# The FFN of a batch spread in chunks over the attention steps, with one tile's scaling and the Wo split moved

### Which function is being tuned?

```python
mod = (_silu(c) @ wmod).reshape(4, 6, 1, -1)
sa, ca, ga, sb, cb, gb = (mod[:, k] for k in range(6))
ga, gb = (... for each: sign(g) * max(|g|, 0.25))
h = _layernorm(x) * (1 + ca) + sa
# attention: q, k, v of h with biases, rope on q and k, causal softmax over 512 keys,
# context, merged heads @ Wo.T + bo
x = x + ga * attention(h)
h = _layernorm(x) * (1 + cb) + sb
# FFN
f = square(relu(h @ ternary(W_fc).T))          # 1024 hidden features
f = f * rsqrt(mean(square(f)) + eps)
x = x + gb * (f @ ternary(W_proj).T)
```

### Which lines change?

The FFN of batches 0 to 2 is no longer a stage: from the quad after the second norm on, a part of it is done in each of ten steps of three quads (chunk s is made in step s of twelve, split in step s+1, the products with W_proj come in halves in steps 4, 5, 8 and 9 in banks of `t_bank`, and the root mean square in step 9); the finish of the output follows in the next batch's product with Wo. The clipped chunk goes into `ffn_h` and is squared there in place. The widest of the four score tiles (128x512) is scaled by ScalarE instead of VectorE, at the head of its step; the factor 1024 moves from that scaling to the splitting of the turned probabilities. Wo is loaded in four parts and split in eight pieces of two heads, in steps 12 to 19, in place of two halves in the first quad; the effective bias moves from the first quad into the first product with Wo. Each piece of the first norms of batches 1 to 3 is done one step later. The last batch's FFN stays a stage of its own, with four places for split chunks instead of three.

```diff
+        scratch = sb("scratch", [P, 4, S], F32)
+        stage_wo = [scratch[:, 2 * k:2 * k + 2].rearrange("p s n -> p (s n)").rearrange("p (h n) -> p h n", h=J) for k in range(2)]
+        ffn_h = x_in
+        ffn_acc, ffn_rr = scratch[:, 0], scratch[:, 1]
+        ffn_sq, spare = scratch[:, 2], scratch[:, 3]
...
+        def pieces(norm, early=None):
+
+            return [(early, 3) if early else None] + [(norm, k) if norm else None for k in range(3)]
+
         def schedule(eng, quad, out_product, norm_step, ffn, unrolled=False):
-
 
 
             for q in range(3):
                 quad(q, 0, q * J, q * J - J, Uses(LN_USES + (q > 0) * (FIRST_USES + (q - 1) * (QUAD_USES + LN_USES)), int(q > 0)),
-                     norm=first_norm(q + 1), first=q == 0)
-            def batch(b, u, turns):
+                     norms=pieces(first_norm(q + 1), first_norm(q) if q else None), first=q == 0)
+
+            def batch(b, u, bank, head, turns, early=None):
                 g = b * QUADS + QUADS
-                quad(g - 1, b, 3 * J, 2 * J, Uses(u, 1))
-                quad(g, b + 1, 0, H - J, Uses(u + QUAD_USES, 1))
-                out_product(b, Uses(u + 2 * QUAD_USES, 1))
-                u = u + turns
-                quad(g + 1, b + 1, J, 0, Uses(u + 2 * QUAD_USES, 1), norm=second_norm(b))
-                ffn(b, Uses(u + (3 * QUAD_USES + LN_USES), 1))
-                quad(g + 2, b + 1, 2 * J, J, Uses(u + (3 * QUAD_USES + LN_USES + FC + MS_USES), 1))
-
-            batch(0, LOOP_BASE, PIECES)
+                quad(g - 1, b, 3 * J, 2 * J, Uses(u, bank), norms=pieces(None, early), ffn=(1, b - 1) if head else None)
+                quad(g, b + 1, 0, H - J, Uses(u + (QUAD_USES + head * PART_USES[1]), bank), ffn=(2, b - 1) if head else None)
+                u, bank = u + (2 * QUAD_USES + head * HEAD_USES), bank
+                out_product(b, Uses(u, bank))
+                u, bank = u + turns, (bank + turns) % 2
+                quad(g + 1, b + 1, J, 0, Uses(u, bank), norms=[(second_norm(b), k) for k in range(J)])
+                quad(g + 2, b + 1, 2 * J, J, Uses(u + (QUAD_USES + LN_USES), bank), ffn=(0, b))
+
+            batch(0, LOOP_BASE, LOOP_BASE % 2, 0, TURN_USES, first_norm(3))
...
             b, g = B - 1, B * QUADS
-            u = b * BATCH_USES + LOOP_BASE + PIECES
-            quad(g - 1, b, 3 * J, 2 * J, Uses(u, 1))
-            quad(g, B, 0, H - J, Uses(u + QUAD_USES, 1), drain=True)
+            u = (b - 1) * BATCH_USES + SECOND_BASE
+            quad(g - 1, b, 3 * J, 2 * J, Uses(u, bank), ffn=(1, b - 1))
+            quad(g, B, 0, H - J, Uses(u + QUAD_USES + PART_USES[1], bank), drain=True, ffn=(2, b - 1))
...
+        def part_step(ffn, j):
+
+            return 3 * J if ffn is None else ffn[0] * J + j
+
+        def chunk_made(s):
+
+            return s < FC
+
+        def chunk_split(s):
+
+            return 0 < s <= FC
+
+        def y_part(s):
+
+            return {J: (0, 0), J + 1: (0, 1), 2 * J: (1, 0), 2 * J + 1: (1, 1)}.get(s)
+
+        def mean_square(s):
+
+            return s == 2 * J + 1
...
+        WO_HEADS = 2
+
+        def wo_piece(g, j):
+
+            return (g - 3) * J + j if isinstance(g, int) and g in (3, 4) else None
+
...
-            def load_wo(half):
-                if half == 0:
-                    sp.wait_ge(w_hi, 3)
-                    sp.wait_ge(w_lo, 3)
-                heads = slice(half * H // 2, (half + 1) * H // 2)
-                sp.dma_start(stage_wo[:, heads], woT[heads].rearrange("h p n -> p h n")).then_inc(wo_loaded[half], 16)
+            def load_wo(part):
+                if part >= 2:
+                    sp.wait_ge(wo_lo, 2 * (part - 1))
+                sp.dma_start(stage_wo[part % 2], woT[part * J:(part + 1) * J].rearrange("h p n -> p h n"))\
+                    .then_inc(wo_loaded[part % 2], 16)
...
+                    s = part_step(ffn, j)
+                    if chunk_split(s) and s > 1:
+                        add_squares(s - 1, ffn[1], ffn_sq)
+
+            def add_squares(c, b, square):
+
+                pool.wait_ge(f_squared, b * FC + (c + 1))
+                if c > 1:
+                    pool.wait_ge(f_summed, b * (FC - 1) + (c - 1))
+                nc.gpsimd.tensor_tensor(ffn_acc, ffn_acc, square, ALU.add).then_inc(f_summed, 1)
...
+                if not (isinstance(b, int) and b == 0):
+                    pool.wait_ge(f_rrms, b)
+                    finish_y(pool, nc.gpsimd, b - 1, range(DC))
...
-                nc.scalar.activation(pT_split[:, (j + 1) % 2, 0, t_cols(use)], bank[:, 0:t_width(use)], ACT.Copy).then_inc(pT_hi, 1)
+                nc.scalar.activation(pT_split[:, (j + 1) % 2, 0, t_cols(use)], bank[:, 0:t_width(use)], ACT.Copy,
+                                     scale=P_SCALE).then_inc(pT_hi, 1)
...
+                    s = part_step(ffn, j)
+                    if normalise:
+                        scale_wide(n, 1 - j % 2)
...
+                    if chunk_split(s):
+                        hidden_high(s - 1, ffn[1], hid_split[s - 1])
...
+                    if norms[j]:
+                        norm_step(norms[j][1], norms[j][0], uses)
+                    piece = wo_piece(g, j)
+                    if piece is not None:
+                        act.wait_ge(wo_loaded[piece // 2 % 2], 16 * (piece // 4 + 1))
+                        nc.scalar.activation(wo_split[:, 0, wo_heads(piece)], wo_staged(piece), ACT.Copy,
                                              scale=WO_SCALE).then_inc(wo_hi, 1)
-                if first:
-                    add_bias()
-
-            def add_bias():
-
-                act.wait_ge(ctx_free, 1)
+                    if chunk_split(s):
+                        square_hidden(s - 1, ffn[1], ffn_sq if s > 1 else ffn_acc)
+                    if chunk_made(s):
+                        uses.next()
+                    if y_part(s):
+                        uses.next()
+                    if mean_square(s):
+                        root_mean_square(ffn[1], uses)
+
+            def scale_wide(n, slot):
+
+                act.wait_ge(rcp_done, n - 2)
+                o, w = S_OFF[WIDE], P * (WIDE + 1)
+                nc.scalar.activation(prob[:, slot, o:o + w], s_flat[:, o:o + w], ACT.Copy,
+                                     scale=row_rcp[:, slot, WIDE:WIDE + 1]).then_inc(wide_done, 1)
+
+            def hidden_high(c, b, to):
+
+                nc.scalar.activation(ffn_h[:, c % 2], ffn_h[:, c % 2], ACT.Square).then_inc(f_act, 1)
+                act.wait_ge(f_act, b * FC + (c + 1))
+                nc.scalar.activation(to[:, 0], ffn_h[:, c % 2], ACT.Copy).then_inc(f_hi, 1)
+
+            def square_hidden(c, b, to, slots=1):
+
+                if c > slots:
+                    act.wait_ge(f_summed, b * (FC - 1) + (c - slots))
+                nc.scalar.activation(to, ffn_h[:, c % 2], ACT.Square).then_inc(f_squared, 1)
+
...
-                for qt in S_TILES:
+                for qt in NARROW_TILES:
                     o, w = S_OFF[qt], P * (qt + 1)
                     nc.vector.tensor_scalar(prob[:, slot, o:o + w], s_flat[:, o:o + w],
-                                            row_rcp[:, slot, qt:qt + 1], P_SCALE, ALU.mult, ALU.mult).then_inc(prob_done, 1)
+                                            row_rcp[:, slot, qt:qt + 1], None, ALU.mult).then_inc(prob_done, 1)
 
             def turned_low(n, j, use, uses):
 
                 _, bank = uses.next()
                 dve.wait_ge(pT_hi, n * 3 + (use - 8))
                 hi, lo = (pT_split[:, (j + 1) % 2, t, t_cols(use)] for t in range(2))
-                nc.vector.tensor_tensor(lo, bank[:, 0:t_width(use)], hi, ALU.subtract).then_inc(t_free, 1)
+                nc.vector.scalar_tensor_tensor(out=lo, in0=bank[:, 0:t_width(use)], scalar=P_SCALE, in1=hi,
+                                               op0=ALU.mult, op1=ALU.subtract).then_inc(t_free, 1)
...
+                    if chunk_split(s):
+                        hidden_low(s - 1, ffn[1], hid_split[s - 1])
...
+                    piece = wo_piece(g, j)
+                    if piece is not None:
+                        dve.wait_ge(wo_hi, piece + 1)
+                        nc.vector.scalar_tensor_tensor(out=wo_split[:, 1, wo_heads(piece)], in0=wo_staged(piece),
+                                                       scalar=WO_SCALE, in1=wo_split[:, 0, wo_heads(piece)], op0=ALU.mult,
                                                        op1=ALU.subtract).then_inc(wo_lo, 1)
-                if first:
-                    sum_bias()
+                    if chunk_made(s):
+                        positive_part(s, ffn[1], uses)
+                    if y_part(s):
+                        take_y(*y_part(s), ffn[1], uses)
+                    if mean_square(s):
+                        take_mean_square(uses)
+
+            def positive_part(c, b, uses):
+
+                u, bank = uses.next()
+                dve.wait_ge(t_full, u + 1)
+                if c >= 2:
```

(123 more changed lines are left out.)

196 lines of the change are left out of this document (82 added, 114 removed).

### What did one profiled run look like?

The page is one execution under the profiler, slowest core; times in us unless marked ns, Lnnn a source line. Parts: engine busy times, 40 slices in busy tenths (PEclk is TensorE's granted clock), DMA queues, the critical chain, the costliest instruction groups (busy, mean ns, idle before and its releaser), DMA issues.

```text
span 888.4 us, 15914 instructions
## 1 busy us (share of the span) xinstructions
PE 765.3 (86%) x4808; PEld 459.5 (52%) x4808; DVE 667.1 (75%) x1231; ACT 566.9 (64%) x1285; POOL 560.6 (63%) x454
## 2 busy tenths in 40 slices
PE   7758787899969887999998887999998887998965
PEld 5335454566535534666645534666545534665522
DVE  4689989898788975898808866889818866985435
ACT  3557767677735775787806776777807666775335
POOL 1777687688625648888817559788807458884005
PEclk7769899999989998999999998999999998999988
DMA  8642332332202203232202203222202203321000
GB/s 285 172 112 58 93 78 62 92 73 53 68 24 48 48 1 95 52 70 60 62 1 49 48 1 95 63 60 66 56 1 48 48 1 95 70 50 25 1 1 24
DMA packets 31845, 53.52 MB, mean 60 GB/s; under 512 B 5264, under 2 KB 8336, under 8 KB 31760
## 3 DMA queue, kind: packets, MB, share of 16 engines
q1 hardware_dynamic: 31760, 52.48, 22.9%
HBM read 16.81 MB, written 2.10 MB: 21 GB/s over the span
## 4 chain that ended last, share of the span: by engine, by line
PE 51%; DVE 17%; issue 11%; POOL 10%; ACT 8%; DMA 2%; POOLq 0%; DVEq 0%; ACTq 0%; SPq 0%
PE q_bank L953 9%; PE k_bank L953 9%; PE ctx_bank L953 7%; PE s_bank L953 7%; PE t_bank L953 7%; PE t_bank L1013 7%; POOL rotated L471 3%; DVE prob L746 2%; POOL rotated L474 2%; DVE arena L720 2%; DVE pT_split L754 2%; DVE neg_max L760 2%; DMA x_in<-in_xT 2%; ACT arena L666 1%; ACT pT_split L559 1%
## 5 line engine op out<-in xcount | busy, mean ns | idle before, releaser
L474 POOL TENSOR_TENSOR rotated<-rotated,turned 128x512 f32<-128x512 f32 x128 | 172.3, 1346 | 10.0
L471 POOL TENSOR_TENSOR rotated<-swapped,cos_sin 128x512 f32<-128x512 f32 x128 | 166.4, 1300 | 9.7 <-DMA swapped<-biased 9.6
L559 ACT ACTIVATE pT_split<-t_bank 128x512 f16<-128x512 f32 (+1 forms) x192 | 94.4, 524 | 100.3 <-PE t_bank L1013 100.3
L1013 PE MATMUL t_bank<-ident,prob 128*128 128x128 f32 x640 | 97.4, 285 | 56.4 <-DVE prob L746 36.4
L488 POOL TENSOR_TENSOR k_split<-rotated,k_split 128x512 f16<-128x512 f32 x64 | 73.9, 1154 | 102.0 <-ACT k_split L572 102.0
L754 DVE TENSOR_TENSOR pT_split<-t_bank,pT_split 128x512 f16<-128x512 f32 (+1 forms) x192 | 109.3, 596 | 29.9 <-ACT pT_split L559 27.7
L953 PE MATMUL s_bank<-k_split,q_split 128*128 128x512 f16 (+3 forms) x768 | 131.0, 308 | 0.0
L578 ACT ACTIVATE s_bank<-s_bank,neg_max 128x512 f32<-128x512 f32 (+3 forms) x256 | 128.4, 502 | 0.0
L746 DVE TENSOR_SCALAR prob<-s_bank,row_rcp 128x512 f32<-128x512 f32 (+3 forms) x256 | 123.3, 544 | 2.3
L953 PE MATMUL ctx_bank<-pT_split,v_split 128*128 128x512 f16 (+3 forms) x768 | 117.5, 303 | 0.0
L1013 PEld LDWEIGHTS t_bank<-ident,prob 128*128 128x128 f32 x640 | 71.3, 145 | 85.3 <-issue 44.1
(11 more groups left out here) (128 smaller groups left out, 1192.8 us busy)
## 6 DMA issues: line engine op xcount, KB each, us to landing
swapped<-biased SPq DMA_DIRECT2D x256, 128.0 KB, 2.3
residual<-in_wqkvT SPq DMA_DIRECT2D x9, 512.0 KB, 7.0
x_in<-in_xT SPq DMA_DIRECT2D x4, 512.0 KB, 5.6
arena<-in_woT SPq DMA_DIRECT2D x2, 1024.0 KB, 5.9
residual<-in_xT SPq DMA_DIRECT2D x4, 512.0 KB, 5.2
out_T<-residual SPq DMA_DIRECT2D x8, 256.0 KB, 2.0
arena<-in_wqkvT SPq DMA_DIRECT2D x3, 512.0 KB, 7.6
prob<-in_wmod SPq DMA_DIRECT2D x1, 1024.0 KB, 10.3
```

Source lines behind the costliest of these rows:

```text
L471: nc.gpsimd.tensor_tensor(rotated[:, i], swapped[:, i], cos_sin[:, 1], ALU.mult).then_inc(rope_sin, 1)
L474: nc.gpsimd.tensor_tensor(rotated[:, i], rotated[:, i], turned[:, i], ALU.add).then_inc(rope_done, 1)
L559: nc.scalar.activation(pT_split[:, (j + 1) % 2, 0, t_cols(use)], bank[:, 0:t_width(use)], ACT.Copy).then_inc(pT_hi, 1)
L1013: last = nc.tensor.transpose(bank[:, o:o + P], prob[:, (j + 1) % 2, of:of + P], ident[:, :])
```

### How fast was the old version?

| What | Value |
|---|---|
| time, median of three | 894.55 us |
| time of the profiled execution | 890.21 us |
| its span | 888.4 us |
| TensorE (PE) matmuls busy | 765.3 us, 86% |
| VectorE (DVE) busy | 667.1 us, 75% |
| ScalarE (ACT) busy | 566.9 us, 64% |
| GpSimd (POOL) busy | 560.6 us, 63% |
| mean granted TensorE clock, share of full | 0.949 |
| chain that ended last: PE, DVE, issue, POOL, ACT | 51%, 17%, 11%, 10%, 8% |

### Did it help?

The kernel now needs 5.1% more time.

The change made the kernel slower: 940.23 us (median of four runs, 936.21 to 946.84) against 895.22 us, a ratio of 1.0508 (95% interval 1.0429 to 1.0587). The profiled execution took 943.53 us.

A forecast was written before the change was run, and what follows sets the result against it. Prediction: TensorE bounds plain steps, small waits the FFN with the step after, VectorE is nearest the bound in the first quads; 894.5 - 18 (FFN spread) - 9 (early part) = 867 us, range 848 to 888.

The forecast's parts named there:

- The FFN's stage and the bubble behind it: FFN and following step of three batches: spreading the matmuls fills 8.4 us of idle TensorE each, 25 us at most.
- take off 7 us: Steps carrying a chunk: ScalarE's 9.3 us nearly equals TensorE's time, so in-order waits cut the 25 us gain to 18.
- The strongest way to the other side: Widest tile queued on ScalarE delays transposes 0.6 us on 64 steps, 38 us, giving 906 us; slower by over 1%: 0.08.
- The early part: First quads on VectorE: widest tile 6.8 us and moved Wo 5.8 us, 12.6 us relieved, 9 counted.
- Wo's pieces: Splitting of Wo moved to later steps: lands where other engines bound; no cost was counted.
- The effective bias: Its move to a later place: lands where other engines bound; no cost was counted.
- the 27 forecast: Whole kernel: total gain of 27 us, 18 from spreading the FFN and 9 from the early part.

### Why was the prediction wrong?

It forecast 867 us and a gain; the kernel took 940.23 us, 45 us more than before. The main cause is an order in TensorE's queue: the matmuls that make a chunk of the FFN stand in front of the step's value product and wait there until VectorE has emptied a bank of `t_bank`, 2.07 us in a step that the trace shows, and all that follows from the value product waits with them. With the value product put first, and nothing else changed, the kernel took 881.46 us, 59 us less; with TensorE's order left and the bank emptied earlier in VectorE's queue it took 901.05 us, 39 us less. A second queue adds to it: GpSimd waited up to 6.61 us for the square of a chunk in front of the next step's rotation; with the squares added a step later alone it took 911.09 us, and with both 862.17 us.

- *The FFN's stage and the bubble behind it give back 25 us over three batches.* This counted TensorE's idle time alone, 8.4 us a batch, with its matmuls neither gained nor lost. As made, the change lost 54.6 us there instead. With both orders mended the counting came out nearly right: the twelve attention steps from the one ahead of the FFN's old stage took 124.3 us instead of 132.9 in batch 0, so 8.6 us less; in the next two batches it was 4.5 and 8.9 us, so 22 us in all.
- *A step is 9.3 us of ScalarE against some 9.8 of TensorE; that is so close that in-order waits will show; take off 7 us.* This is the step that failed. It set sums of busy time side by side, and priced the order of the queues at 7 us without reading who would stand behind whom. The two orders cost 78 us (940.23 less 862.17). The figure of 7 us came from ScalarE, which in the long steps was busy 44.77 of 74 us: not the bound at all. A simple step is a loop over several queues, and its time was the length of the way round. The trace's chain from one chunk's matmuls to the next goes by the value product, the projections and the transposes on TensorE, their high part on ScalarE, then on VectorE their low part, row maxima, a product of k's rotation, the chunk's low part and the emptying of the bank: 11.6 us, where TensorE had some 9.6 us of work (8.7 of a plain step and 0.87 of the chunk). Where the long steps begin, the chain turns off to ScalarE's split of k, GpSimd's low part of k and GpSimd's wait for the square.
- *The strongest way to the other side: the widest tile on ScalarE holds up the transposes, 906 us.* The sign was right and the mechanism wrong. With the widest tile back on VectorE the kernel took 960.88 us, 21 us more. The plain step behind a spread FFN took 8.7 us, as before, with the tile on ScalarE.
- *The early part gains 9 us on VectorE.* The relief was there, and larger: VectorE's reciprocal of the row sums, one a step, started in step 12 at 154.0 us against 166.3 before, 12.3 us ahead, of which 6.2 us stood already at the first one. But it was given back: in steps 12 to 19, which carry the pieces of Wo, a step took 10.0 us (the first 11.8) against 8.8, and at step 19 the lead was 2.0 us (225.7 against 227.7).
- *Wo's pieces land where other engines bound, so they cost nothing.* Wrong in the same way as the main cause. VectorE's part of a piece waited 1.68 us for ScalarE's, which stands behind the context copy, and the next step's row sums stood behind that. With that part a step later (on the kernel with both orders mended) the steps took 8.5 us and the whole 850.91 us instead of 862.17. The effective bias, put at nothing in the same sentence of the prediction, was not tried by itself.

That the kernel with the first two orders mended, 862.17 us, lies near the 867 us forecast is in part luck: the spans of the profiled executions differ by 26.9 us from before, close to the 27 forecast, but of them the FFN's stretches gave 22 instead of 18, and all that lies ahead of them 3 instead of 9; some 2 us lie elsewhere.

With all three orders mended the change is worth 5% (ratio 0.9522); as made, it costs 5%. What was spread was right, where it was put into the queues was not.

### What carries over to other kernels?

Work that is moved into another stage's slack has to be placed in each engine's queue, and idle time in sums does not say where. For each moved instruction ask what it waits for and what stands behind it in its queue: here something that could run (the value product, the rotation, the row sums) stood behind something that could not yet, and a wait of 2 us on TensorE came back as 1.6 us a step, or as up to 5.9 us together with GpSimd's wait for the square (11.6 against 10.0 us, and 15.9 against 10.0, with the two orders as made and as mended). Put the new work behind the old work of its step, or take the result of the step before; the profile shows a wrong place as an idle gap in front of a new instruction whose successor waits for something long since done.

### What did the runs show of the hardware that was not expected?

The chunk's low part on VectorE, two inputs in SBUF, took 0.68 us for seven of the eight chunks of the last FFN, where GpSimd was not at work as it began (0.92 in the eighth, where it was), and 1.38 to 1.47 us in all the spread steps. There GpSimd's subtraction for the low part of k (1.15 us) had begun 0.3 us ahead of it (0.2 at the 1.47); in the third step with a chunk of batch 0, 0.83 us of the 1.38 lie beside that subtraction and 0.55 us behind. Moved behind the emptying of the bank, where only 0.17 us of it meet the subtraction, it took 0.72 us. GpSimd's addition of the squares, 1.27 us in the spread steps of the changed kernel, took 1.72 us where, put a step later, it began 0.8 us after the start of VectorE's low part. The Trainium skill, in "SBUF — State Buffer", section "Who interferes with whom", says that a VectorE instruction with two SBUF inputs contends with a GpSimd instruction that reads SBUF, and that the order of issue decides who is blocked; the trace agrees in these numbers.

In that step TensorE stood for 2.07 us, made a chunk in 0.87 us at the full clock, and then its value product took 3.23 us in place of 1.79. The busy times of that stretch (window and length; TensorE's matmuls and weight loads, VectorE, ScalarE, GpSimd; granted clock, DMA share, GB/s):

```profile
342.98:346.21 3.23, 3.23 (x14) 1.79 (x13) 2.04 (x5) 0.00 (x0) 0.00 (x0) 0.53 0.00 0
```

The granted clock was 0.53, the lower of its two levels (1.2 GHz of 2.4) for nearly all of it. One step earlier the same wait was followed by a value product of 1.79 us, so such a wait did not always bring the clock down, and what decides it is not shown. How much of the 45 us the clock took in single steps is not separated here; over the whole span its mean was 0.949 before and 0.958 after.
